# Order of two pieces of TensorE work and of two VectorE products in the second layer's linear attention

**Trace summary.** The page is one execution under the profiler, slowest core; times in us unless marked ns, Lnnn a source line. Parts: engine busy times, 40 slices in busy tenths (PEclk is TensorE's granted clock), DMA queues, the critical chain, the costliest instruction groups (busy, mean ns, idle before and its releaser), DMA issues.

```text
span 75.4 us, 1853 instructions; the slowest of 8 cores (74.4 to 75.4 us)
## 1 busy us (share of the span) xinstructions
PE 63.8 (85%) x711; PEld 44.8 (59%) x711; DVE 63.1 (84%) x157; ACT 47.7 (63%) x102; POOL 21.8 (29%) x35
## 2 busy tenths in 40 slices
PE   4999877998899794999996989999999999878020
PEld 1336534885478472576773666559896888767010
DVE  0099999899999959998898997897898989966890
ACT  3377189049999919498787947944962079569200
POOL 7030000700699940003900000640000961390000
PEclk9999999999999999999999999999999999999995
DMA  0949799999889300000299430003898000000002
GB/s 0 200 36 226 183 323 288 317 333 296 288 298 379 126 32 0 0 0 0 4 108 177 175 101 0 0 9 11 128 224 183 11 9 0 0 0 0 4 0 70
DMA packets 4602, 8.55 MB, mean 113 GB/s; under 512 B 850, under 2 KB 3698, under 8 KB 4338
## 3 DMA queue, kind: packets, MB, share of 16 engines
q1 hardware_dynamic: 4016, 8.23, 43.2%
q10 hardware_dynamic: 578, 0.21, 2.0%
HBM read 8.29 MB, written 0.16 MB: 112 GB/s over the span
## 4 chain that ended last, share of the span: by engine, by line
PE 42%; DMA 28%; DVE 9%; SPq 8%; ACT 6%; issue 3%; DVEq 1%
DMA iscale_bf<-in_iscale 24%; DMA fk<-in_fside 4%; PE bank L860 4%; PE bank L768 3%; PE bank L894 3%; PE bank L603 3%; PE bank L876 3%; PE bank L843 3%; PE bank L671 2%; PE bank L854 2%; PE bank L774 2%; DVE fwd_odd L1001 2%; ACT L405 2%; PE bank L592 2%; PE bank L689 2%
## 5 line engine op out<-in xcount | busy, mean ns | idle before, releaser
L405 ACT ACT_TABLE_LOAD x6 | 7.7, 1283 | 1.3 <-PEq L1407 1.2
L592 PE MATMUL bank<-consts_bf 128*128 128x256 bf16 (+1 forms) x24 | 5.0, 311 | 1.9 <-DVE q_heads L1098 1.5
L611 PE MATMUL bank<-still 128*128 128x512 bf16 x13 | 4.9, 555 | 1.1 <-POOL still L330 1.1
L999 DVE TENSOR_TENSOR_SCAN bwd_odd<-seq,numbers 128x255 f32<-128x255 f32 (+1 forms) x8 | 5.6, 716 | 0.0
L461 ACT ACTIVATE probs<-bank 128x1024 f32<-128x1024 f32 x4 | 3.9, 1020 | 2.6 <-PE bank L603 2.6
L1001 DVE TENSOR_TENSOR_SCAN fwd_even<-numbers,seq 128x256 f32<-128x256 f32 x8 | 5.3, 678 | 0.0
L1270 DVE TENSOR_TENSOR probs<-bank,wmask 128x1024 f32<-128x1024 f32 x4 | 4.8, 1218 | 0.6 <-PE bank L894 0.6
L999 DVE TENSOR_TENSOR_SCAN bwd_even<-seq,numbers 128x255 f32<-128x255 f32 x8 | 5.2, 667 | 0.0
L1001 DVE TENSOR_TENSOR_SCAN fwd_odd<-numbers,seq 128x256 f32<-128x256 f32 (+1 forms) x8 | 5.1, 673 | 0.0
L1082 DVE TENSOR_REDUCE row_max<-bank 128x4 f32<-128x1024 f32 x4 | 4.8, 1218 | 0.0
L592 PEld LDWEIGHTS bank<-consts_bf 128*128 128x128 bf16 x24 | 1.9, 97 | 4.2 <-DVE q_heads L1098 2.0
(11 more groups left out here) (252 smaller groups left out, 182.2 us busy)
## 6 DMA issues: line engine op xcount, KB each, us to landing
switch<-in_switch SPq DMA_DIRECT2D x1, 2048.0 KB, 16.0
wmask<-decay_rows SPq DMA_DIRECT2D x2, 1024.0 KB, 8.5
weights<-in_weights SPq DMA_DIRECT2D x1, 1280.0 KB, 19.2
weights<-in_weights SPq DMA_DIRECT2D x1, 768.0 KB, 7.3
weights<-in_weights SPq DMA_DIRECT2D x1, 512.0 KB, 10.1
consts<-in_consts SPq DMA_DIRECT2D x1, 470.5 KB, 8.8
fk<-in_fside SPq DMA_DIRECT2D x1, 256.0 KB, 2.9
x<-in_x SPq DMA_DIRECT2D x1, 256.0 KB, 3.6
```

The costliest lines, as they stand in the source:

```text
L405: A.add_instruction(mybir.InstLoadActFuncSet(name=nc.get_next_instruction_name(), act_func_set_id=which))
L592: mm(four(base + g, n)[:, :, masked_at[kind]], identb, (later if masked_at is LATER else later_turned).unsqueeze(1).to_broadcast([P, 512 / ...
L611: mm(bk(at), still[:, 0:P], still[:], start=True, stop=True)
L999: return V.tensor_tensor_scan(b, seq[:, m, k, 1:T][:, ::-1], decay.to_broadcast([P, T - 1]), 0.0, ALU.add, ALU.mult)
```

**Old kernel.**

- median of 3 runs: 77.3 us (76.82 to 77.66)
- profiled execution: 77.22 us, span 75.4 us (core 2; cores 74.4 to 75.4)
- TensorE busy: 63.8 us, 85% (711 products)
- VectorE busy: 63.1 us, 84%
- ScalarE busy: 47.7 us, 63%, of it 7.7 us in 6 table loads
- GpSimd busy: 21.8 us, 29%
- granted TensorE clock: 0.976 to 0.995 (mean by core); 1.00 on core 2 from 56 to 68 us

**Task.**

```python
r, k, v = xr @ Wr.T, xk @ Wk.T, xv @ Wv.T        # split into heads
g = silu(xg @ Wg.T)
att = rc @ kc * w_mat                            # decayed scores: product, then mask of powers of w
yc = att @ vc + rc @ state * wb
new_state = ws * state + kc * wk @ vc
...
var = mean(square(y - mu))
yn = ((y - mu) / sqrt(var + EPS)) * gamma + beta
out = yn * g @ Wo.T
...
x = x + out
x = x + fp8_product(scan(x), weight)             # the last part
```

**Modification.** On TensorE the second half of the scores is issued ahead of the gate's products instead of behind them. On VectorE the third masked product is issued ahead of the gated product instead of behind it. Nothing else differs.

```diff
@@ TensorE
             tokens(3, wvc[:], mixv, 0).then_inc(s["v1_full"], 1)
+            rwkv_scores(1)
             pe.wait_ge(s["mixg"], 1)
             channels(7, "g1", lambda k: mixg[:, k]).then_inc(s["g_full"], 1)
 
-            rwkv_scores(1)
             pe.wait_ge(s["kdec"], 1)
@@ VectorE
             scan(3, 0, True, 0)
+            decay_scores(2)
             dve.wait_ge(s["sig_g"], 1)
             V.tensor_tensor(flat(gated_g[:]), flat(sgate[:]), bk(7)[:, 0:M], ALU.mult).then_inc(s["gated"], 1)
-            decay_scores(2)
             dve.wait_ge(s["state_full"], 1)
```

**After the run.** Run time went up by 2.6%.

The changed kernel takes 79.44 us (median of 10, 78.6 to 81.07) against 77.32 us for the kernel before (median of 10): a ratio of 1.0255, 95% interval 1.0206 to 1.0304, so it is slower by about 2.0 us. (The ratio leaves out the executions that fell into the chip's slower state, so it is not the quotient of the two medians.) In the profiled execution of the changed kernel (81.06 us) two cores, 3 and 6, reach this stage 2.3 to 3.1 us later than the others: their TensorE stood idle from 29 to 30 us, and their granted clock was 0.50 from 31 to 34 us, both ahead of the change. A second profiled execution of the same kernel (78.84 us) has the same times in this stage on all eight cores: first squares at 7.85 or 7.86 us after the first masked product, the end at 16.66 to 16.76.

What follows compares the result with a forecast made beforehand. The prediction took ScalarE's in-order run from the gate's sigmoid to the first squares, with serial work behind, as the bound: 77.3 + 1.65 = 78.95, less a little given back, 78.9 us, range 78.2 to 79.5.

Steps and rivals of the forecast that it cites:

- The second scores start only about 0.2 us earlier: TensorE's second scores, waiting for VectorE's first two masked products to read PSUM, start at about 60.85 instead of 61.05 us.
- The gate's products and the sigmoid move by 1.9 us: Gate's products on TensorE, issued behind the second scores, end near 63.0 instead of 61.1 us, shifting ScalarE's sigmoid.
- The slack ahead of the squares is 0.25 us: On ScalarE, gate terms end at 64.30 and squares start at 64.55 us; shifted by 1.9, squares start 1.65 late.
- Nothing behind the squares absorbs it: Squares, variance, normalization, output projection, sigmoid and final product follow in series, with no slack for the delay.
- VectorE's part is small: Third masked product ends about 0.35 us earlier, state update starts about 0.4 later; both precede the squares' new start.
- The term of 1.65 us: Delay of ScalarE's first squares, added to the 77.3 us of the kernel before.
- The strongest way to the other side: Sigmoid's delay stays below ScalarE's slack; second scores' 0.2 us gain reaches the end: 77.1 us; chance within 1% 0.09.

**Why the prediction was right, and where its steps were off.**

The prediction was 78.9 us (78.2 to 79.5), slower, because the gate's sigmoid would come 1.9 us later and ScalarE's in-order run behind it would delay the first squares by 1.65 us, with everything behind them in series. The kernel took 79.44 us, 1.0255 times the time before (1.0206 to 1.0304): slower, by the mechanism forecast, and only 0.06 us inside the upper end of the range.

**The main cause of the loss is ScalarE's program order.** The sigmoid of the gate, a table load (1.28 us), the reciprocal (a logarithm and an exponential of 0.42 us each) and two gate terms (0.68 us together) stand ahead of the first squares, and TensorE needs the squares for the variance product, behind which it has the rest of its work. With the gate's products issued behind the second scores, the sigmoid starts 4.80 instead of 2.82 us after the first masked product, the first squares at 7.85 instead of 6.22, and the end comes 1.60 us later (16.65 instead of 15.05). Three runs show it. Three extra copies on ScalarE alone, in the kernel before with the order on every engine untouched, moved the squares by 1.01 us and the end by 0.98, ratio 1.0168 (1.0101 to 1.0235). TensorE's order changed alone, which put the product from the state 0.73 us later still than the whole change does, left the squares at the same 7.85 us, ratio 1.0231 (1.0167 to 1.0295). And in the changed kernel, the squares issued ahead of the gate terms and of half of the reciprocal gave 0.86 us back, ratio 1.0100 (1.0054 to 1.0146).

Point by point:

- *The second scores start only about 0.2 us earlier, since they wait for VectorE to have read the banks.* Held: 2.50 instead of 2.72 us after the first masked product, behind a TensorE idle time of 0.60 us that ends with that read. TensorE was full there before, so putting waiting work ahead of ready work opened the gap.
- *The gate's products and the sigmoid move by 1.9 us.* Held: 1.88 and 1.98 us.
- *The slack ahead of the squares is 0.25 us, so 1.65 us reach them.* Held: 1.63. The real slack is nearer 0.35, as squares start some 0.1 us before the gate terms' recorded end (65.43 against 64.85 + 0.68 = 65.53), and the sigmoid moved 0.08 more than forecast; the two misses cancel, which is luck. The copies bear this out: 1.34 us put in, 1.01 through.
- *Nothing behind the squares absorbs it.* Held: 1.63 us at the squares, 1.60 at the end.
- *VectorE's part is small: the third masked product ends 0.35 us earlier, the state starts 0.4 us later.* Roughly: 0.22 us earlier (4.92 instead of 5.14) and 0.49 us later (5.56 instead of 5.07). VectorE's order changed alone moved the end by 0.23 us, ratio 1.0034 (1.0003 to 1.0066).
- *Left out: TensorE's own delay.* The prediction looked at the state update on VectorE, and not at the state and token products on TensorE, which stand behind the gate's products and a gap of 0.60 us. They put the product from the state 0.68 us later. It did not show in the sum, since ScalarE's 1.63 us covers it. With the squares issued ahead of the gate terms 0.74 us remained: there the product from the state would have allowed the squares at about 6.90 us (an estimate: 0.42 us behind its start, as in the kernel before), and ScalarE, done with the logarithm, started them at 6.96, so the delay is a second limit close behind ScalarE's, and the two were not separated.
- *The time, 78.9 us.* The term of 1.65 us was right to 0.05 us (1.60 from the first masked product to the end), and yet the loss measured is 2.0 us. The lower end of the ratio's interval, 1.0206, is just 1.6 us, and the changed kernel measured once more beside the kernel before had 1.0233 (1.016 to 1.0307). There the median core went from 74.7 to 76.3 us, which is the 1.6; the slowest core, which sets the time, went from 75.1 to 77.15 (medians of the executions). So the excess of 0.4 us lies in the slowest core, and the prediction had no term for it. A part of it may be TensorE's clock. In the profiled execution of the changed kernel, core 1 had this (stretch us, its length, busy us and instructions by engine, granted clock, DMA):

```profile
66.00:68.00 2.00, 1.51 (x35) 1.15 (x36) 0.97 (x4) 1.25 (x4) 1.84 (x3) 1.00 0.00 0
68.00:70.00 2.00, 2.00 (x11) 2.00 (x12) 1.26 (x5) 1.43 (x4) 0.19 (x1) 0.54 0.00 0
70.00:72.00 2.00, 2.00 (x11) 1.82 (x10) 0.53 (x2) 1.01 (x2) 0.00 (x0) 0.61 0.00 0
```

  and its output projection took 1.92 us for eight products, where core 2 has 1.06:

```profile
68.68 1.92 PE L954 MATMUL bank<-eu,weights 128*128 128x128 f32 x8
```

  From the squares to the end core 1 took 9.85 us, the others 8.80 to 8.90. All eight cores had waited 1.16 or 1.17 us for the squares, and the other seven have 1.06 us for the projection. Over all executions whose cores are on record, 20 of 128 cores of the changed kernel had a mean clock below 0.970 and none of 208 of the kernel before; but 1 of 80 had it with a doubled table load of which only one ran, and 2 of 80 with VectorE's order changed alone, where the wait is 0.23 us. With TensorE's wait filled by idle products it was none of 40, but the time did not change measurably (1.0211, 1.0162 to 1.0259, beside 1.0233). And with TensorE's order changed alone the ratio was 1.0231 with no such core among 32: in its trace the slowest core started the first masked product at 58.32 us, the others at 57.20 to 57.80, and all took 16.65 to 16.75 us from there. So a core that is late ahead of the change, by chance, makes an excess too. What share of the 0.4 us is the clock's stays open.

The strongest way to the other side, that the sigmoid's delay stays within the slack, fell on its first step: the sigmoid moved by 1.98 us where the slack is 0.35.

The Trainium skill, in "ScalarE: Activation LUTs", under "What ACT_TABLE_LOAD costs", gives a load of about 1283 ns and a drain of about 1380 ns for each switch of set. The load agrees with the rows here (1.28 us). The drain does not show: the sigmoid ends at 62.76 us, the load runs from 62.78 to 64.06, and the logarithm starts at 64.08, so the switch cost 1.32 us in all; the measurement decides, and the sum went by the rows.

**What to carry to other kernels.**

Work moved ahead on a full engine pushes something back, and what counts is the consumer of the work pushed back: follow that consumer's engine in program order up to the next thing that the critical engine waits for, and compare the shift with the idle time in front of it. Here 1.98 us of shift met 0.35 us of slack. And before putting work ahead, ask whether it is ready: the scores were waiting for a buffer, so most of the gain was turned into an idle time of 0.60 us.

**What the hardware showed that was not expected.**

- Where TensorE waited 1.16 to 1.23 us for the squares, the granted clock fell on some cores behind that wait, to 0.50 to 0.69 of full speed in stretches of 2 us (most of that time 1.2 GHz instead of 2.4), and cost that core 1.0 us: core 1 of the changed kernel, and core 5 of the kernel with ScalarE delayed by copies (from the first masked product to the end 17.08 instead of 16.03 to 16.15 us). Their output projection took 1.92 us. These are 2 of the 24 traced cores with such a wait; on the other 22, and on all 48 traced cores whose wait in the same place was 0.23 to 0.32 us, it took 1.06 us. By the Trainium skill, "TensorE: Matmul & The Clock Gate", section "What's actually happening", "the default state is throttled, and activity releases the throttle"; the traces agree in that the two low stretches follow idle time, but most cores with the same idle time kept the full clock.
- A table load written twice in a row left six loads in the trace, not seven, and the time as it was (ratio 1.000, 0.9975 to 1.0025). A delay that is to be trusted is one whose instructions are seen in the trace of the run.
